# Layer statistics made where they are used: batches 1 to 3 inside the second attention, inverse roots on GpSimd, half of a sum moved behind the normalising

**Profile.** One profiled execution on the slowest core, in us unless ns is written; L12 is line 12 of the kernel. 1 busy time (PEld: TensorE's weight loads), 2 busy tenths in 40 slices (PEclk: granted clock), 3 DMA queues, 4 the chain that ended last, 5 costly groups with the idle time before them and its releaser, 6 DMA issues.

```text
span 1312.7 us, 23463 instructions
## 1 busy us (share of the span) xinstructions
PE 1223.0 (93%) x8006; PEld 1076.2 (82%) x8006; DVE 948.0 (72%) x2867; ACT 860.7 (66%) x2452; POOL 622.7 (47%) x678
## 2 busy tenths in 40 slices
PE   4899999999999999999997975899999999999896
PEld 3789999999999999999886864688878878877786
DVE  5776666666666666666675786788888888886784
ACT  3666666666666666666566742678778778788451
POOL 1734425344253442532342543466657667676353
PEclk9999999999999999999999996899999999999997
DMA  4000000000000000010002120000000000000001
GB/s 147 1 33 1 33 1 1 33 1 33 1 1 33 1 33 1 1 33 1 1 1 68 41 75 31 19 2 20 1 1 20 1 1 20 1 1 1 1 17 49
DMA packets 17592, 25.06 MB, mean 19 GB/s; under 512 B 6209, under 2 KB 13505, under 8 KB 16577
## 3 DMA queue, kind: packets, MB, share of 16 engines
q1 hardware_dynamic: 17472, 23.55, 5.9%
HBM read 19.09 MB, written 2.10 MB: 16 GB/s over the span
## 4 chain that ended last, share of the span: by engine, by line
PE 78%; DVE 12%; ACT 6%; issue 2%; POOL 1%; DMA 0%; POOLq 0%; DVEq 0%; ACTq 0%
PE bank L960 20%; PE bank L962 19%; PE bank L961 19%; PE bank L976 9%; PE bank L1234 5%; DVE xn L1549 1%; DVE stats L1541 1%; DVE bank L1619 1%; ACT a_probs L1308 1%; PE bank L1195 1%; PE bank L1053 1%; PE bank L1031 1%; PE bank L1196 1%; PE bank L1207 1%; DVE OP_lo L1553 1%
## 5 line engine op out<-in xcount | busy, mean ns | idle before, releaser
L2012 POOL TENSOR_TENSOR a_probs<-a_probs,a_rinv 128x128 f32<-128x128 f32 (+3 forms) x256 | 184.4, 721 | 394.2 <-DVE a_rinv L1626 394.2
L1619 DVE CUSTOM_DVE_ANT_0 bank<-bank,mask 128x128 f32<-128x128 f32 (+3 forms) x512 | 249.3, 487 | 48.4 <-PE bank L962 48.1
L1308 ACT ACTIVATE a_probs<-bank,a_negmax 128x128 f32<-128x128 f32 (+3 forms) x256 | 135.1, 528 | 168.2 <-DVE a_negmax L1619 168.2
L2012 POOL TENSOR_TENSOR b_probs<-b_probs,b_rinv 128x256 f32<-128x256 f32 (+2 forms) x192 | 157.2, 829 | 110.3 <-DVE b_rinv L1626 105.5
L1308 ACT ACTIVATE b_probs<-bank,b_negmax 128x128 f32<-128x128 f32 (+3 forms) x256 | 136.7, 534 | 19.8 <-DVE b_negmax L1619 18.1
L1256 ACT ACTIVATE a_PTh<-bank 128x384 fp32r<-128x384 f32 (+2 forms) x256 | 105.2, 411 | 27.0 <-PE bank L976 26.7
L1553 DVE TENSOR_TENSOR a_PTl<-bank,a_PTh 128x384 fp32r<-128x384 f32 (+2 forms) x256 | 115.9, 453 | 9.0 <-ACT a_PTh L1256 0.5
L976 PE MATMUL bank<-ident_f,a_probs 128*128 128x128 f32 x640 | 111.7, 273 | 6.6 <-DVE a_PTl L1553 6.5
L1256 ACT ACTIVATE b_PT<-bank 128x256 f32<-128x256 f32 (+3 forms) x256 | 98.3, 441 | 24.9 <-PE bank L976 24.8
L960 PE MATMUL bank<-OP_hi,a_W_hi 128*128 128x512 f32 x256 | 107.2, 419 | 4.0 <-DVE a_Vl L1553 2.5
L962 PE MATMUL bank<-OP_hi,a_W_lo 128*128 128x512 f32 x256 | 102.3, 400 | 0.0
(11 more groups left out here) (214 smaller groups left out, 4055.4 us busy)
## 6 DMA issues: line engine op xcount, KB each, us to landing
raw<-wa SPq DMA_DIRECT2D x7, 1024.0 KB, 4.7
X<-x SPq DMA_DIRECT2D x4, 512.0 KB, 7.0
b_wo<-wout_b SPq DMA_DIRECT2D x4, 512.0 KB, 4.4
out<-X SPq DMA_DIRECT2D x16, 128.0 KB, 1.8
raw<-wa SPq DMA_DIRECT2D x4, 256.0 KB, 5.8
b_qbt<-wqb_t SPq DMA_DIRECT2D x8, 128.0 KB, 2.6
b_wqraw<-wqb_pe SPq DMA_DIRECT2D x8, 128.0 KB, 4.7
OP_hi<-OP_hi SPq DMA_DIRECT2D x8, 128.0 KB, 2.3
```

Source lines behind the costliest of these rows:

```text
L1308: e.activation(probs_of(w, n, i), bank[kb][:, 0:cols], ACT.Exp, bias=negmax[:, n % 8, i:i + 1], scale=-1.0, accum_out=rowsum[:, n % 8, i:i ...
L1619: e.tensor_tensor_reduce(s_ap, s_ap, mask[:, SEQ - cols:SEQ], (-SCALE_A, -SCALE_B)[w], 3.0e38, ALU.add, ALU.min, (a_negmax, b_negmax)[w][: ...
L2012: e.tensor_tensor(pr, pr, (a_rinv, b_rinv)[w][:, n % 8, i:i + 1].to_broadcast([P, cols]), ALU.mult).then_inc(normed[w].next(n, i), 1)
```

**Timings so far.**

- median of the timed runs: 1315.42 us
- the profiled execution's own time: 1314.51 us
- its span: 1312.7 us
- granted TensorE clock, mean: 0.974
- busy: TensorE / VectorE / ScalarE / GpSimd: 1223.0 / 948.0 / 860.7 / 622.7 us

**Task.**

```python
x = x + attention_a(layernorm(x))   # 16 heads of 128, causal, biases
x = x + mixture(layernorm(x))       # conv over batch, silu, gated linear attention, top-1 router, per-head norm
x = x + attention_b(layernorm(x))   # low-rank q and kv, rope, causal, 16 heads
x = x + mixture(layernorm(x))

def layernorm(x, eps=1e-05):
    m = mean(x); v = var(x)
    return (x - m) / sqrt(v + eps)
```

**Modification.** The two `rstd` steps of all 16 tiles around the first mixture go. A new step `p_rstd`, on GpSimd, makes the inverse roots of a range of tiles with an add and a power of -0.5: for the mixture in two parts (tiles 0 to 11, and 12 to 15), for the second attention one batch at a time. Statistics after the mixture's sums are made for batch 0's tile only; batches 1 to 3 get theirs in the new step `b_stats`, 3.0 slots before their normalising, and `p_rstd` comes 1.5 slots before it. Of the mixture's last sum, the half with batches 0 and 1 stays; the other half is added after batch 0 is normalised (`m_x_last`). `b_begin` on TensorE and ScalarE no longer waits for that half, and the holders of the PSUM banks are carried over it.

```diff
@@ plan, end of the first attention
+            if TPB * n + i == TPB * UNITS_A + 10:
+                do("p_rstd", 0, NT - TPB)
+            if TPB * n + i == TPB * UNITS_A + 17:
+                do("p_rstd", NT - TPB, NT)
@@ plan
-    do("rstd", 0, NT)
     do("m_begin", 0)
     mixture(0)
     do("m_end", 0)
+    do("p_rstd", 0, TPB)
+    do("b_norm", 0)
+    do("m_x_last")
     do("b_begin")
-    do("rstd", 0, NT)
@@
-        at(t + SLOT["norm"], "b_norm", b)
+        if b:
+            at(t + SLOT["norm"] - 3.0, "b_stats", b)
+            at(t + SLOT["norm"] - 1.5, "p_rstd", TPB * b, TPB * b + TPB)
+            at(t + SLOT["norm"], "b_norm", b)
@@ bookkeeping
             elif step == "b_begin":
-                holder.clear()
                 rings.update(acc=0, s=0, t=0)
@@ TensorE
                 elif step == "b_begin":
-                    q.wait_ge(*m_x_added.after(0, 3, 1))
-                    q.wait_ge(*aggregated.after("m", 0, 3))
                     q.wait_ge(*n_low.after(3))
                     q.wait_ge(*bw_split.after(3))
@@ ScalarE
                 elif step == "b_begin":
-                    q.wait_ge(*m_x_added.after(0, 3, 1))
-                    q.wait_ge(*aggregated.after("m", 0, 3))
+                    q.wait_ge(*gates_made.after(0, 3, BATCH - 1))
+                    for m_ in range(BATCH):
+                        q.wait_ge(*kv_made.after("v", 0, 3, m_))
@@ VectorE
+                elif step == "b_stats":
+                    (b,) = k
+                    tile_stats(range(4 * b, 4 * b + 4), step, b)
@@
+                    q.wait_ge(*p_rstd.after(rstd_for["m"], 1))
                     e.scalar_tensor_tensor(out=M["shift"][:, :], in0=moments[:, :, 0], scalar=-1.0, in1=rstd[:, :],
@@
-                elif step == "m_x":
-                    w, c = k
-                    for half in range(2):
+                elif step in ("m_x", "m_x_last"):
+                    w, c = k or (0, 3)
+                    for half in range(2) if (w, c) != (0, 3) else (int(step == "m_x_last"),):
...
-                    if w == 0:
-                        q.wait_ge(*m_x_added.after(w, c, 1))
-                        tile_stats([4 * l + c for l in range(BATCH)], "m", w, c)
+                    if w == 0 and step == "m_x":
+                        q.wait_ge(*m_x_added.after(w, c, 0))
+                        tile_stats([c], "m", w, c)
@@
                     if b:
                         free, key = xn_free[step, b]
                         q.wait_ge(*free.after(*key))
+                    else:
+                        q.wait_ge(*mix_turned.after(0, 3, KT - 1))
+                    q.wait_ge(*p_rstd.after(rstd_for[(b,)], 1))
                     for j in range(4):
                         last = normalise(j, 4 * b + j)
@@ GpSimd
+                if step == "p_rstd":
+                    a, z = k
+                    q.wait_ge(aggregated.sem, p_rstd_of[at])
+                    q.wait_ge(*power_set.after())
+                    if rstd_prior is not None:
+                        q.wait_ge(*p_rstd.after(rstd_prior, 1))
+                    rstd_prior = at
+                    e.tensor_scalar(var_eps[:, 0:z - a], moments[:, a:z, 1], EPS, None, ALU.add).then_inc(
+                        p_rstd.next(at, 0), 1)
+                    q.wait_ge(*p_rstd.after(at, 0))
+                    e.tensor_tensor(rstd[:, a:z], var_eps[:, 0:z - a], power[:, 0:z - a], ALU.pow).then_inc(
+                        p_rstd.next(at, 1), 1)
+                    full_rows = p_rstd.after(at, 1)
```

More of the change, by code:

```diff
@@ L329, in hybrid_program @@
         rstd = keep("rstd", [P, NT])
-        var_eps = keep("var_eps", [P, TPB])
-        power = keep("power", [P, TPB])
+        var_eps = keep("var_eps", [P, NT - TPB])
+        power = keep("power", [P, NT - TPB])
         half_taps = keep("half_taps", [P, KT, 2])
@@ L519, in hybrid_program @@
         taps_halved.expect()
-        in_rstd, in_made, in_low = (tally(n) for n in ("in_rstd", "in_made", "in_low"))
+        in_rstd, in_made, in_low, p_rstd = (tally(n) for n in ("in_rstd", "in_made", "in_low", "rows_rstd"))
         tri_zero, tri_made, shift_made = (tally(n) for n in ("m_tri_zero", "m_tri_made", "m_shift_made"))
@@ L574, in hybrid_program @@
         xn_read, xn_free = None, {}
-        rstd_of = {}
+        rstd_last, rstd_for = None, {}
+        rstd_of, p_rstd_of = {}, {}
         for at, (step, *k) in enumerate(STEPS):
@@ L580, in hybrid_program @@
                 aggregated.expect("x", *k)
+            elif step == "b_stats":
+                summed.expect(step, *k)
+                aggregated.expect(step, *k)
+            elif step == "p_rstd":
+                p_rstd_of[at] = len(aggregated.value)
+                rstd_last = at
+                for j in range(2):
+                    p_rstd.expect(at, j)
             elif step == "rstd":
@@ L667, in hybrid_program @@
             elif step == "m_begin":
+                if k[0] == 0:
+                    rstd_for["m"] = rstd_last
                 tri_zero.expect(*k)
@@ L780, in hybrid_program @@
                     m_out_made.expect(*k, half)
+            elif step == "m_x_last":
+                m_x_added.expect(0, 3, 1)
             elif step == "m_x":
                 for half in range(2):
-                    m_x_added.expect(*k, half)
+                    if (*k, half) != (0, 3, 1):
+                        m_x_added.expect(*k, half)
                 if k[0] == 0:
@@ L799, in hybrid_program @@
                 bxn_made.expect(*k)
+                rstd_for[k] = rstd_last
                 assert xn_read or k == (0,)
@@ L1982, in _ @@
             e.memset(power[:, :], -0.5).then_inc(power_set.next(), 1)
-            for step, *k in STEPS:
-                if step == "a_bias":
+            rstd_prior = None
+            for at, (step, *k) in enumerate(STEPS):
+                if step == "p_rstd":
[11 more added lines that the diff above has]
+                    full_rows = p_rstd.after(at, 1)
+                elif step == "a_bias":
                     (b,) = k
@@ L2020, in _ @@
                     q.wait_ge(*power_set.after())
-                    e.tensor_scalar(var_eps[:, :], moments[:, tiles, 1], EPS, None, ALU.add).then_inc(in_rstd.next(l, 0), 1)
+                    e.tensor_scalar(var_eps[:, 0:TPB], moments[:, tiles, 1], EPS, None, ALU.add).then_inc(in_rstd.next(l, 0), 1)
                     q.wait_ge(*in_rstd.after(l, 0))
-                    e.tensor_tensor(rstd[:, tiles], var_eps[:, :], power[:, :], ALU.pow).then_inc(in_rstd.next(l, 1), 1)
+                    e.tensor_tensor(rstd[:, tiles], var_eps[:, 0:TPB], power[:, 0:TPB], ALU.pow).then_inc(in_rstd.next(l, 1), 1)
                     full_rows = in_rstd.after(l, 1)
```

**Effect.** The edit hardly moved the run time (+0.28%).

The changed kernel takes 1319.28 us (median of 11 runs, 1317.02 to 1320.85); the kernel before, in its 11 runs beside them, 1315.56 us (1314.53 to 1316.41). The ratio is 1.0028, 95% interval 1.0019 to 1.0038: 3.7 us slower, where 3.0 us faster was forecast. The profiled execution took 1318.9 us, with a span of 1317.1.

The account below looks back on a forecast made before the run. TensorE was taken to bound the second attention, a VectorE and ScalarE chain the first mixture. 1315.4 - 3.7 + 0.9 = 1312.6, a little less for a shorter low-clock stretch: 1312.4 us, range 1309.0 to 1315.6.

Parts of the forecast that it names:

- the cost: Second attention: 1.8 us of VectorE work enters three times, partly absorbed by the queues' lead; 0.3 us each, 0.9 in all.
- strongest way to the other side: Second attention: each batch's added statistics delay TensorE in full (5.4 us), gains inside the mixture vanish; 1318.4 us.
- Slower by over 0.2%: Whole kernel: the outcome that the change makes it slower by over 0.2%, given a chance of 0.10.
- The entry of the second attention: Before batch 0's normalising: one tile's statistics, an add and a power remain, normalising starts near 810.95 instead of 812.83; gain 1.9 us.
- A further 0.2 us: Behind TensorE's 5.07 us wait at the attention's entry: a shorter low-clock stretch, taking the forecast from 1312.6 to 1312.4 us.
- The entry of the mixture: After aggregation: add and power replace a square root with table load, ScalarE's first normalising moves from 705.94 to 705.45; gain 0.5 us.
- Inside the mixture: First mixture: three of four tiles' statistics leave VectorE after each sum, one such group in the chain; gain about 1.3 us.
- The sum of the gains: Mixture's entry 0.5 us, inside the mixture 1.3 and second attention's entry 1.9, together 3.7 us.

**Why the prediction was wrong.**

The forecast was 3.7 us of gains at the mixture and its two ends, 0.9 us of losses inside the second attention, and so 3 us less. In the profile, matmul for matmul, the gains came to about 3.4 us (0.65 at the entry of the mixture, 1.1 inside it, 1.6 at the entry of the attention), though not all from where they were expected. The losses inside the attention were 6 us, and the profile after has 2.5 us more from a low-clock stretch that the forecast didn't have.

**The main cause** is the statistics of batches 1 to 3, made by VectorE inside the second attention, with their roots on GpSimd behind them. With both put back into the mixture and its end, and everything else of the change kept, the kernel took 1312.3 us instead of 1319.3: 7.0 us, almost twice the measured loss. With the statistics alone put back in (made a second time) it took 1318.3 us, with the roots alone 1314.5 us.

The single costs add up to 8.3 us, somewhat more than both together; a median holds clock changes elsewhere as well. In the traces the attention lost 4.2 us by the statistics alone, 0.9 by the roots alone, and 5.9 by both. At batch 1 the two add up (1.8 and 0.75, 2.4 together), and VectorE waits for the root with the roots alone (0.94 us) as with both (1.06 us). The 0.9 us more than the sum lies at batches 2 and 3 (1.75 and 1.8 by both, for 1.2 and 0.1 each alone), where VectorE waits for no root; there normalising took 1.94 us with both, because a softmax scaling on GpSimd, moved back by the root, started with it, and 1.38 with the statistics alone. That this is the whole of it was not tested by itself.

**The step that failed** was the cost: the forecast took it that most of each batch's 1.8 us of VectorE work "will be absorbed by the lead of the queues; I take 0.3 us each", 0.9 in all, where 5.9 was lost. The row it used was an average: VectorE 32.83 of 40 us busy. 18% free looks like room, but free time at some other moment doesn't help what stands in line now.

In the timeline before the change, VectorE had no idle time between 851.55 and 861.26 us, just where the slot lay, and ScalarE already waited up to 1.17 us for a row maximum (2.47 us after). Statistics of 1.8 us in front of a row maximum held back that maximum, the exponential behind it (1.64 us) and the matmul that needs its bank (1.23 us). TensorE, busy for all of 20.00 us in that window before, was busy for 18.39 after, and none of it was won back up to the next batch (1.25 us late at 865 us, 1.31 at 945). The measured losses per batch are 2.4, 1.75 and 1.8 us.

Cutting the statistics into single tiles at four places, with the same work in all, took 1316.7 us against 1318.3 in one piece, so part of the loss is the block; how much is open, since by the medians 4.1 of the 6.0 us of the block stay, whereas in the traces single tiles cost 1.7 us at batch 1 and nothing at batches 2 and 3, where the block cost 1.2 each. The forecast's strongest way to the other side (the full 1.8 us each, no gain inside the mixture, 1318.4 us) was the right size against 1319.3, and batch 1 exceeded its 1.8 us because of the root. Slower by over 0.2% had a chance of 0.10, for no reason that a row gave. It had the right mechanism, with 5.4 us for the attention against 5.9 measured, but not the 2.5 us of the low-clock stretch. The Trainium skill, "Perfetto Trace Analysis", section "Optimization Strategy", says to look at the gaps of the engine that bounds and at the semaphore that ends them; done the other way round here, on the row in which no gap was left, it gives the warning: what is put on the chain from maximum to exponential opens one, as the 1.23 us show.

**The entry of the second attention** was priced at 1.9 us and measured 1.97 (2.97 us from the half sum to the normalising, 4.94 before). The pieces were nearly right: one tile's statistics and aggregation took 0.64 us for an expected 0.6, the add on GpSimd 0.23 for 0.4, the power 1.04. A further 0.2 us was expected from a shorter low-clock stretch behind TensorE's wait, and it was shorter (6.8 us from 814.7, 10.2 us from 811.7 before). Both end at about the same time of the clock, though (821.5 and 821.9), so matmuls that ran at full clock before, just behind 821.9, came early enough to run at low clock after: 0.8 us of the lead went there. At 850 us the lead won at this entry was 1.6 us.

**The entry of the mixture** was priced at 0.5 us, and the matmuls there come 0.65 us earlier (from -0.33 to -0.98 us against the kernel before). In the profile it is more than lost at once, by a low-clock stretch that the profile before doesn't have. Kernel before, and kernel after, busy time and clock (the figure before the last two) in 712 to 720 us:

```profile
712.00:720.00 8.00, 5.45 (x33) 5.36 (x34) 3.08 (x6) 6.36 (x15) 0.00 (x0) 1.00 0.05 12
```

```profile
712.00:720.00 8.00, 6.43 (x25) 6.42 (x26) 3.08 (x6) 5.13 (x12) 0.00 (x0) 0.57 0.00 1
```

1.00 is 2.4 GHz, 0.57 is mostly 1.2 GHz: 25 matmuls took 6.43 us where 33 had taken 5.45. It cost 2.5 us, a real part of the difference between these two profiles, but not what decides it: without it this pair would still differ by 2.4 us to the slow side. It stands there in all six later profiles, the one with the mixture's entry undone included (1321.7 us, 2.4 us slower than the whole change), and the fastest of them too, 3.4 us below the kernel before. The profiled run of the kernel before (1314.51 us) was 1 us under its median, so other runs of it may well have that stretch; only one was profiled. With the mixture's entry undone, the work up to there is that of the kernel before, and TensorE waited 2.42 us for xn in both, until 707.08 and 707.14; one kept its clock and the other had the low stretch from 716.0. So the change's entry isn't needed for the stretch. The Trainium skill, "TensorE: Matmul & The Clock Gate", section "What's actually happening", has it that the slow state is the default and that activity lifts it. The wait of 5.07 us at the entry of the attention agrees in the profile before (low from 811.7 us, inside the wait, to 821.9, after work had resumed at 814.36); why equal waits at the mixture's entry end differently no profile shows, and that is open.

**Inside the mixture** 1.3 us was expected from taking three quarters of the statistics off VectorE. The delay falls by 1.14 us there (+1.54 to +0.40), which looks like a hit. With the statistics put back into the mixture it falls by 0.9 us all the same (+1.72 to +0.83). So the move was worth about 0.25 us, and the term was five times too large; what took the statistics' place in the chain is open. The rest goes with the low-clock stretch of 17.1 us there, which runs from 784.4 to 801.5 us in the kernel before and from 784.0 to 801.1 after, while the work comes 1.5 us later, so that less of it is slow. A kernel that has the statistics back in the mixture and makes them again in the attention bears this out: there the stretch began 2.0 us later (786.4) with the work 1.6 us late, and nothing was made up (+1.64 to +1.80).

**The sum of the gains** looks right: 3.7 us expected, 3.4 measured once the statistics and roots are out of the attention. But that kernel has the statistics back in the mixture, so the 1.3 us for them is not in it, and its two entries were priced at 2.4. In its profile 0.95 us of the gain arises in the second mixture, which the change doesn't touch (its lead on the kernel before goes from 0.51 us at 1220 us to 1.46 at 1308, with low-clock stretches that fall differently). So the nearness of 3.4 to 3.7, and of its 1312.3 us to the forecast's 1312.4, is luck in good part.

**What to carry to other kernels.**

Work moved out of a stage with room into one where TensorE hardly waits can cost most of its length when it stands ahead of the operation that the next engine is waiting for: here 1.2 to 1.8 us for each 1.8 us of statistics. The average busy share of the engine that gets it didn't show that. In short pieces the same work cost nothing in the trace at two of three places, so the piece and its place count as well as the amount. A place behind the row maximum was not tried. Look in the timeline at the very slot for idle time of that engine, and at who is waiting behind. When a change has several parts, keep those whose trace shows a gain: here the two entries without the move into the attention made the kernel 3.4 us faster than before. And a gain just ahead of or inside a low-clock stretch may be given back in part, or another won by it, when the stretch keeps its time while the work moves.

**What the runs showed of the hardware.**

- A power on GpSimd grows with its columns: 4 columns took 1.04 us and 12 columns 2.29 us, in the kernel with the statistics back in the mixture, whereas the add of 12 columns took 0.25 us:

```profile
815.22 0.25 POOL L2020 TENSOR_SCALAR var_eps<-moments 128x12 f32<-128x12 f32 x1 [3.63 <-DVE moments L1566]
815.55 2.29 POOL L2023 TENSOR_TENSOR rstd<-var_eps,power 128x12 f32<-128x12 f32 x1
```

- Normalising four tiles took 1.38 us at the entry, with GpSimd idle, and 2.11 us at batch 1 inside the attention. There the first two tiles took 0.63 and 0.91 us instead of 0.41; they began 0.14 and 0.12 us after GpSimd operations of 0.61 and 0.87 us had, and each ended 0.15 us after that operation. The Trainium skill, "SBUF — State Buffer", section "Who interferes with whom", says that such a VectorE operation can share a port pair with GpSimd, and that the second to issue is blocked until the first is done; these durations agree, and the 1.89 us of the kernel before, at the same place, does too (one tile of 0.92 us, begun 0.14 us after a GpSimd operation of 0.91).
- Two kernels whose steps are the same up to the first mixture stood 1.6 us apart at 55 us in their profiled runs (low clock for 3.4 us near 50 us in one, for 6.8 us near 49 us in the other), and kept that distance. A difference of a microsecond or two between single profiles must be located before it is believed.
